# Low halves of pair 1 and of late keys on GpSimd, causal mask of the row maxima on TensorE, a new order of events

**Trace summary.** The page is one execution under the profiler, slowest core; times in us unless marked ns, Lnnn a source line. Parts: engine busy times, 40 slices in busy tenths (PEclk is TensorE's granted clock), DMA queues, the critical chain, the costliest instruction groups (busy, mean ns, idle before and its releaser), DMA issues.

```text
span 156.2 us, 2347 instructions; the slowest of 8 cores (154.7 to 156.4 us)
## 1 busy us (share of the span) xinstructions
PE 143.7 (92%) x754; PEld 95.1 (61%) x754; DVE 116.7 (75%) x283; ACT 75.4 (48%) x107; POOL 59.7 (38%) x59
## 2 busy tenths in 40 slices
PE   4979999854999999999999999999999999999982
PEld 4954767543785657746548535756578564758442
DVE  0494888899696789988737858889739558998841
ACT  3008896963568661505166553462545228428130
POOL 3005200007950795019830089999715910000000
PEclk9999999998699999999999999999999999999999
DMA  3899402043020220000000200020000000000000
GB/s 52 242 293 318 157 6 67 0 99 103 21 48 4 67 66 1 0 6 0 0 0 0 59 14 0 0 67 0 0 0 4 0 0 4 0 19 0 0 0 17
DMA packets 3757, 6.78 MB, mean 43 GB/s; under 512 B 665, under 2 KB 1314, under 8 KB 3746
## 3 DMA queue, kind: packets, MB, share of 16 engines
q1 hardware_dynamic: 3746, 6.64, 16.1%
HBM read 3.85 MB, written 0.13 MB: 26 GB/s over the span
## 4 chain that ended last, share of the span: by engine, by line
PE 66%; DVE 19%; ACT 6%; DMA 5%; issue 2%; SPq 1%; DVEq 0%
PE od L876 17%; PE st L863 9%; DVE part L652 9%; PE st L864 8%; PE free L815 7%; PE free L793 4%; DMA x_sb<-in_x 3%; PE free L885 3%; PE od L900 2%; DMA q_hh<-q_hh 2%; PE free L840 2%; ACT xnT L445 2%; DVE k_hl L639 2%; DVE junk L659 2%; ACT q_hh L458 2%
## 5 line engine op out<-in xcount | busy, mean ns | idle before, releaser
L427 POOL TENSOR_TENSOR acc<-acc,pT 128x1024 f32<-128x1024 f32 (+7 forms) x29 | 46.2, 1595 | 34.3 <-PE od L876 25.5
L511 ACT ACTIVATE pT<-st 128x1024 f32<-128x1024 f32 (+1 forms) x32 | 31.1, 974 | 36.0 <-PE st L864 35.7
L863 PE MATMUL st<-q_hh,k_hl 128*128 128x512 f32 (+4 forms) x96 | 33.6, 355 | 1.6 <-DVE q_lm L623 1.6
L864 PE MATMUL st<-q_lm,k_h 65*128 65x512 f32 (+4 forms) x96 | 30.4, 342 | 0.0
L876 PE MATMUL od<-pT,v_sb 128*64 128x512 f32 (+7 forms) x176 | 30.3, 467 | 0.0
L652 DVE TENSOR_REDUCE part<-free 128x1 f32<-128x512 f32 x35 | 23.6, 688 | 5.9 <-PE free L815 5.4
L815 PE MATMUL free<-k_hl,q_hh 128*128 128x512 f32 (+1 forms) x54 | 23.5, 459 | 2.3 <-DMA q_hh<-q_hh 2.1
L863 PEld LDWEIGHTS st<-q_hh,k_hl 128*128 128x128 f32 x96 | 18.2, 190 | 10.2 <-issue 4.3
L864 PEld LDWEIGHTS st<-q_lm,k_h 65*128 65x128 f32 x96 | 18.2, 190 | 2.0
L876 PEld LDWEIGHTS od<-pT,v_sb 128*64 128x64 f32 x176 | 10.9, 136 | 13.1 <-issue 10.5
L815 PEld LDWEIGHTS free<-k_hl,q_hh 128*128 128x128 f32 x54 | 10.1, 191 | 10.6 <-issue 3.6
(11 more groups left out here) (147 smaller groups left out, 196.1 us busy)
## 6 DMA issues: line engine op xcount, KB each, us to landing
k_h<-k_hl SPq DMA_DIRECT2D x16, 128.0 KB, 2.3
x_sb<-in_x SPq DMA_DIRECT2D x4, 256.0 KB, 8.0
w_sb<-in_w1b SPq DMA_DIRECT2D x1, 580.5 KB, 8.5
w_sb<-in_w SPq DMA_DIRECT2D x1, 576.0 KB
wq_sb<-in_wq SPq DMA_DIRECT2D x2, 256.0 KB, 7.0
wo_sb<-in_wo SPq DMA_DIRECT2D x1, 512.0 KB, 9.8
q_hh<-q_hh SPq DMA_DIRECT2D x2, 256.0 KB, 3.4
wkvg_sb<-in_wkvg SPq DMA_DIRECT2D x1, 264.0 KB, 6.2
```

What stands on the lines that cost most here:

```text
L427: pool.tensor_tensor(total, total, probs(u)[:, :, at:at + w], ALU.add).then_inc(pool_added, 1)
L511: nc.scalar.activation(probs(u)[:, :, lo:], st[u % 2][:, :, lo:], ACT.Exp, scale=SCALE).then_inc(exp_ready, 1)
L863: mm(dst, k_hl[:, kv, keys], q_hh[:, kv, cols], start=True, stop=False)
L864: last = mm(dst, k_h1[:, kv, keys], q_lm[:, kv, cols], start=False, stop=True)
```

**Starting point.**

| what | value |
|---|---|
| median of 3 runs | 158.35 us (157.67 to 159.38) |
| profiled execution, own time | 159.0 us |
| its span on the slowest core | 156.2 us |
| TensorE busy | 143.7 us, 92% |
| VectorE busy | 116.7 us, 75% |
| ScalarE busy | 75.4 us, 48% |
| GpSimd busy | 59.7 us, 38% |
| chain that ended last | PE 66%, DVE 19%, ACT 6%, DMA 5% |

**Task.**

```python
xn = _layernorm(x)
q, k, v = xn @ Wq.T, xn @ Wk.T, xn @ Wv.T                 # 16, 4, 4 heads of 64
scores = einsum('bhqd,bhkd->bhqk', q, k) * HEAD_DIM**-0.5 + causal
attn = softmax(scores) @ v @ Wo.T
shared = gelu(xn @ sw1 + sb1) @ sw2 + sb2
probs = softmax(xn @ gate_w + gate_b); combine = top-2 of probs, others 0
routed = sum over e of combine_e * (gelu(xn @ w1_e + b1_e) @ w2_e + b2_e)
out = x + attn + routed + shared
```

**Patch.**

- The low parts of Q1.0, Q1.1, K0.2 and K0.3 are subtracted by GpSimd, two halves each. For that ScalarE copies the whole bank into a tile `whole` after its two high copies; the bank is free after that copy.
- The causal mask of the row maxima is added by TensorE: after the last chunk's matmul, a matmul of the identity with the mask (256 columns, both in fp32r) accumulates into the same bank, and VectorE does a plain maximum for all chunks. There are 32 such matmuls.
- The ring of probabilities has eight homes; the two new ones are the storage of `wq_sb` and `w1_sb`.
- The layer norm of the core's own rows has its own chain (L0), ahead of the first chunk's (L1).
- GpSimd follows the list of events too, and the list is another sequence.

```diff
-LNCHUNKS = ((-1, 0), (1,), (2, 3))
-LNPARTS = (slice(0, NO + CH), slice(NO + CH, NO + 2 * CH), slice(NO + 2 * CH, XT))
-LNDVE = 2
-NP = 6
+LNCHUNKS = ((-1,), (0,), (1,), (2, 3))
+LNPARTS = (slice(0, NO), slice(NO, NO + CH), slice(NO + CH, NO + 2 * CH), slice(NO + 2 * CH, XT))
+LNDVE = 3
+NP = 8
...
+POOL_LOWS = (("Q", 1, 0), ("Q", 1, 1), ("K", 0, 2), ("K", 0, 3))
...
-    L0 X-1 L1 X0 Q0.0 Q0.1 K0.0 Q0.2 Q0.3 J0.0 I0.0 G X1 M0.0.0.0 M0.1.0.0 M0.0.1.0 F0 M0.1.1.0 M0.0.2.0 F1
-    K0.1 M0.1.2.0 F2 J0.1 M0.0.3.0 M0.1.3.0 F3 M0.0.2.1 V0.0 M0.1.2.1 M0.0.3.1 V0.1 F4 I0.1 M0.1.3.1 T I0.2
-    R0.0 R0.1 K1.0 I0.3 Q1.0 Q1.1 I1.0 S0.0 V1.0 L2 S0.1 J1.0 I1.1 S1.0 M1.0.0.0 A0 M1.1.0.0 K1.1 M1.0.1.0 J1.1
-    V1.1 S1.1 M1.1.1.0 S2.0 M1.0.2.0 X2 M1.1.2.0 S2.1 M1.0.3.0 M1.1.3.0 M1.0.2.1 S3.0 A1 X3 M1.1.2.1 S3.1
-    M1.0.3.1 K0.2 A2 V2.0 M1.1.3.1 P0 R1.0 S4.0 J0.2 V2.1 R1.1 S4.1 C K0.3 A3 M2.0.4.0 S5.0 A4 S5.1 M2.1.4.0
...
+    L0 L1 X-1 Q0.0 Z1 L2 X0 Q0.1 K0.0 W J0.0 I0.0 Q0.2 Q0.3 G M0.0.0.0 X1 M0.1.0.0 M0.0.1.0 M0.1.1.0 F0 I0.1
+    K0.1 M0.0.2.0 J0.1 Q1.0 M0.1.2.0 M0.0.3.0 M0.1.3.0 F1 F2 M0.0.2.1 F3 F4 I0.2 M0.1.2.1 M0.0.3.1 M0.1.3.1
+    I0.3 V0.0 R0.0 T R0.1 Q1.1 I1.0 V0.1 L3 S0.0 V1.0 K1.0 S0.1 K1.1 J1.0 V1.1 S1.0 M1.0.0.0 S1.1 J1.1 S2.0
+    M1.1.0.0 M1.0.1.0 M1.1.1.0 Z2 M1.0.2.0 S2.1 M1.1.2.0 S3.0 M1.0.3.0 X2 M1.1.3.0 S3.1 M1.0.2.1 S4.0 I1.1
+    M1.1.2.1 S4.1 A0 Z3 M1.0.3.1 A1 M1.1.3.1 K0.2 V2.0 J0.2 B1 B2 A2 P0 C R1.0 B3 R1.1 V2.1 A3 X3 M2.0.4.0 S5.0
+    M2.1.4.0 A4 S5.1 A5 M2.0.5.0 K0.3 M2.1.5.0 P1 P2 M2.0.6.0 M2.1.6.0 M2.0.7.0 J0.3 P3 M2.1.7.0 M2.0.4.1 S6.0
+    M2.1.4.1 M2.0.5.1 S6.1 M2.1.5.1 S7.0 M2.0.6.1 A6 V3.0 M2.1.6.1 B4 B6 M2.0.7.1 P4 M2.1.7.1 M2.0.4.2 B7
+    M3.0.4.0 S7.1 M2.1.4.2 M2.0.5.2 M2.1.5.2 M2.0.6.2 S8.0 M2.1.6.2 S8.1 M2.0.7.2 S9.0 S9.1 M2.1.7.2 M2.0.6.3
+    P5 A7 P6 M2.1.6.3 M2.0.7.3 P7 A8 M2.1.7.3 B8 B9 A9 R2.0 P8 R2.1 D0 P9 B11 N0 S10.0 V3.1 B12 S10.1 B13 S11.0
...
+            if u in FIRST:
+                return acc[:, g % 2]
+            n = RING.index(u) % NP
+            if n < NP - 2:
+                return pT[:, n]
+            return wq_sb[:, :, :] if n == NP - 2 else w1_pad[:, 0:2 * W].rearrange("p (e c) -> p e c", e=2)
...
+                if kind == "Z":
+                    if e[1] == 1:
+                        pool.wait_ge(ln_step, LN * LNDVE)
+                    else:
+                        pool.wait_ge(ln_pool, 6)
+                    if lows:
+                        pool.wait_ge(pool_low, 2 * lows)
+                    normalise(e[1])
+                    zs += 1
...
+                if kind in "IJ" and origin(e) in POOL_LOWS:
+                    _, p, c = e
+                    copied = qh_ready if kind == "I" else kh_ready
+                    after = q_copies(origin(e)) if kind == "I" else 2 * nth(origin(e))
+                    pool.wait_ge(whole_ready, WHOLES.index(origin(e)) + 1)
+                    pool.wait_ge(copied, after)
+                    pool.wait_ge(xn_pool, zs)
                     if n:
                         pool.wait_ge(pool_added, n)
-                    total = acc[:, g % 2, :, lo:W]
-                    pool.tensor_tensor(total, total, probs(u)[:, :, at:at + w], ALU.add).then_inc(pool_added, 1)
-                    n += 1
+                    for eo in range(2):
+                        rows, there = slice(HD * eo, HD * eo + HD), slice((1 - eo) * HD, (1 - eo) * HD + HD)
+                        if lows or eo:
+                            pool.wait_ge(pool_low, 2 * lows + eo)
+                        if kind == "I":
+                            pool.tensor_tensor(
+                                by_block(q_lm[0:HD, 2 * p + eo, :], slice(2 * c, 2 * c + 2)),
+                                whole[rows].rearrange("p (h b i) -> p h b i", h=2, i=QB),
+                                by_block(q_hh[rows, 2 * p + eo, :].bitcast(f32), slice(2 * c, 2 * c + 2)),
+                                ALU.subtract).then_inc(pool_low, 1)
+                        else:
+                            pool.tensor_tensor(k_hl[there, 2 * p + eo, W * c:W * c + W], whole[rows],
+                                                      k_hl[rows, 2 * p + eo, W * c:W * c + W].bitcast(f32),
+                                                      ALU.subtract).then_inc(pool_low, 1)
+                    lows += 1
...
+            def whole_copy(e):
+                if e in POOL_LOWS:
+                    if WHOLES.index(e):
+                        act.wait_ge(pool_low, 2 * WHOLES.index(e))
+                    nc.scalar.activation(whole[:, :], bank(e), ACT.Copy).then_inc(whole_ready, 1)
+
             nc.scalar.preload_act_table_set("sqrt_and_others")
+            act.wait_ge(consts, 7)
+            nc.scalar.activation(ident_r[:, :], ident[:, :], ACT.Copy).then_inc(mask_ready, 1)
             for e in ORDER:
...
+                if kind == "W":
+                    act.wait_ge(masks_in, 16)
+                    nc.scalar.activation(mask_r[:, :], all_masks[:, 0:MK], ACT.Copy).then_inc(mask_ready, 1)
...
                         normalise(range(NO), xno)
+                    if k == 1:
                         normalise(chunk(0), x_sb[:, NO:NO + CH, :])
...
-                    if k < len(chunks) - 1:
-                        nc.vector.reduce_max(dst, bank(e)[:, 0:w], AX.X).then_inc(pre_used, 1)
-                    else:
-                        if n == 1:
-                            dve.wait_ge(consts, 8)
-                            dve.wait_ge(masks_in, 16)
-                        if n > 1:
-                            dve.wait_ge(pre_used, n - 1)
-                        nc.vector.tensor_tensor_reduce(out=junk[:, 0:w], in0=bank(e)[:, 0:w],
-                                                       in1=score_mask[:, 2 * MK - w:], scale=1.0, scalar=NEG,
-                                                       op0=ALU.add, op1=ALU.max, accum_out=dst).then_inc(pre_used, 1)
+                    nc.vector.reduce_max(dst, bank(e)[:, 0:w], AX.X).then_inc(pre_used, 1)
                     if b % 4 == 3 and k == len(chunks) - 1:
                         dve.wait_ge(pre_used, n)
...
-                    pe.wait_ge(kl_ready, nth(("K", p, k)))
-                    mm(bank(e)[:, 0:w], q_hh[:, 2 * p + eo, P * b:P * b + P], k_hl[:, 2 * p + eo, W * k:W * k + w],
-                       start=True, stop=True).then_inc(pre_done, 1)
+                    pe.wait_ge(*low_done(("K", p, k)))
+                    last = mm(bank(e)[:, 0:w], q_hh[:, 2 * p + eo, P * b:P * b + P], k_hl[:, 2 * p + eo, W * k:W * k + w],
+                              start=True, stop=k < len(max_chunks(b)) - 1)
+                    if k == len(max_chunks(b)) - 1:
+                        if e == MASKS[0]:
+                            pe.wait_ge(mask_ready, 2)
+                        last = mm(bank(e)[:, w - MK:w], ident_r[:, :], mask_r[:, :], start=False, stop=True)
+                    last.then_inc(pre_done, 1)
```

More of the change, by code:

```diff
@@ L119 @@
[L119 to L128, removed]
@@ new lines @@
+    M3.1.4.0 K1.2 S11.1 S12.0 S12.1 J1.2 O0 M3.0.5.0 M3.1.5.0 S13.0 B14 S13.1 M3.0.6.0 M3.1.6.0 S14.0 M3.0.7.0
+    S14.1 M3.1.7.0 S15.0 M3.0.4.1 D1 P10 P11 P12 P13 N1 B15 M3.1.4.1 M3.0.5.1 S15.1 S16.0 S16.1 O1 M3.1.5.1
+    M3.0.6.1 S17.0 M3.1.6.1 S17.1 M3.0.7.1 S18.0 K1.3 B16 M3.1.7.1 M3.0.4.2 S18.1 P14 P15 J1.3 M3.1.4.2
+    M3.0.5.2 M3.1.5.2 S19.0 M3.0.6.2 M3.1.6.2 S19.1 S20.0 M3.0.7.2 M3.1.7.2 S20.1 M3.0.6.3 S21.0 B17 M3.1.6.3
+    M3.0.7.3 A18 B18 M3.1.7.3 S21.1 A19 A20 P16 P17 R3.0 S22.0 R3.1 S22.1 B19 Y0 S23.0 B20 S23.1 A21 S24.0
@@ L131 @@
+    S24.1 Y1 S25.0 S25.1 P18 B21 B22 A22 P19 B24 B25 P20 P21 P22 B26 P23 P24 P25 S26.0 S26.1 Y2 B27 Y3 S27.0
+    S27.1 S28.0 S28.1 D2 S29.0 B28 S29.1 S30.0 N2 S30.1 Y4 S31.0 S31.1 S32.0 B29 A31 O2 B30 S32.1 S33.0 B31 A32
+    S33.1 P26 B32 S34.0 S34.1 A33 S35.0 S35.1 P27 P28 A34 P29 P30 B33 P31 D3 A35 B34 P32 P33 N3 P34 P35 O3
 """)
@@ L134 @@
 assert [e[1:] for e in KINDS["X"]] == [(c,) for c in range(-1, NC)]
+assert [e[1] for e in KINDS["B"]] == SUMMED
 assert [e[1] for e in KINDS["P"]] == [e[1] for e in KINDS["S"] if e[2]] == list(range(NU))
@@ L142, in nth, with low, low_count, origin @@
     return KINDS[e[0]].index(e) + 1
+def low(e):
+    return ({"Q": "I", "K": "J"}[e[0]], *e[1:])
+def low_count(e):
+    same = [x for x in ORDER if x[0] in "IJ" and (origin(x) in POOL_LOWS) == (e in POOL_LOWS)]
+    return same.index(low(e)) + 1
+def origin(e):
+    return ({"I": "Q", "J": "K"}[e[0]], *e[1:])
 def q_copies(e):
@@ L150, in release @@
 def release(e):
+    if e in POOL_LOWS:
+        return ORDER.index(e)
     return ORDER.index(({"Q": "I", "K": "J", "D": "N"}.get(e[0], e[0]), *e[1:]))
@@ L163, in placed @@
             banks[e] = [4 + (STEPS[e[1]][0] if e[0] == "P" else e[1]) % 2]
-        elif e[0] in "LANTBIJ":
+        elif e[0] in "LANTBIJWZ":
             continue
@@ L181 @@
 BANKS, BEFORE = placed()
+WHOLES = [e for e in ORDER if e in POOL_LOWS]
```

(97 more changed lines are left out.)

9 lines of the change are left out of this document (3 added, 6 removed).

**Estimate beforehand.** It took TensorE as busiest, its path broken by waits for operands and for VectorE's reading of the maxima's banks. 158.35 - 3.0 (VectorE) - 3.0 (hole, clock) - 0.2 (own rows) + 3.8 (masks) = 155.95, about 156.0 us, range 152.0 to 160.2.

**Effect.** The edit saved 5.0% of the run time.

The kernel took 150.49 us (150.3 to 150.69) against 158.28 us, a ratio of 0.950 (95% interval 0.945 to 0.956): 7.8 us faster.

The account below looks back on a forecast made before the run.

Parts of the forecast that it names:

- VectorE's relief: VectorE loses eight low-part halves (5.5 us) and 32 accumulator reads (2.6 us), 8.1 us busy; 3.0 us estimated to reach the end.
- one run of 4.28 us of maxima: At 61.6 us in the chain before, maxima alone run over VectorE; the saved busy time pays only in such places.
- the hole and the clock: TensorE's idle time before 40 us and the 0.82 clock after: 2.0 us and 1.0 us recovered, 3.0 us.
- 2.6 us of accumulator reads: VectorE's 32 accumulator reads in the row maxima go away, 2.6 us of the 8.1 us busy time saved.
- the late duplication of the queries of pair 1: Queries made late, duplication landing 3.72 us after 34.3 us; the new order makes Q1.0 during the first maxima.
- the own rows' chain: Separate layer norm chain for the core's own rows: query projection starts sooner, but not the keys; 0.2 us gained.
- its strongest way to the slower side: Hole moves behind GpSimd's slower halves, masks' 3.8 us stay, only 1.5 us recovered: 160.6 us; slower by over 1%, chance 0.20.
- The mask matmuls' cost: TensorE gets 32 mask matmuls of 256 columns, about 0.12 us each: 3.8 us added, nearly all on the path.
- GpSimd and ScalarE had room: ScalarE's four copies and GpSimd's eight halves (about 10 us) fall on engines with room, yet may delay a key chunk or sum.
- a window of one core at 0.82: Stretch after 40 us in the kernel before, clock granted at 0.82: 1.4 us of lost speed, 1.0 us estimated recovered.

**Why the prediction was on the right side and too small.**

It forecast a gain of 2.4 us, to 156.0 us (152.0 to 160.2); the kernel took 150.49 us, 7.8 us less than before and outside the range.

**The main cause.** What the time fell by is above all VectorE's four low parts that GpSimd now makes, in an order that lets them pay. Given back to VectorE in the new order, they cost 5.1 us of the 7.8 (ratio 0.982 instead of 0.950, about 1.2 us of doubt). They stood in VectorE's queue ahead of the low half of the first keys of group 1, for which TensorE had nothing else to do: with them back it stood for 2.1 us, and on most cores the clock fell to its lower level of 1.2 GHz behind the hole. With them on GpSimd that hole is 0.43 us and the clock stays at 1.00. About 4 of the 5.1 us are work and waiting, about 1 is the clock: cores that kept a clock of 0.995 or more had spans of 152.0 us with the low halves back and of 148.0 us in the kernel after (medians).

**The step that failed: VectorE's relief was sized by a guess at its share of the chain.** The prediction let 3.0 us of 8.1 us of saved busy time reach the end, since it saw one run of 4.28 us of maxima. The runs show 5.1 us for the low halves alone, out of 5.5 us of busy time; part of that is the hole and the clock, which the prediction had as another term. The larger miss is the mask. With the causal mask back on VectorE the kernel is 1.6 us slower, and its 32 matmuls, measured by issuing each twice, cost 3.2 us; if leaving them out saves as much as adding them costs, the mask's relief of VectorE is worth 4.8 us gross, out of 2.6 us of accumulator reads. The prediction counted only those reads, and about 1 us of them as reaching the end (their share of its 3.0), so it had the mask as a net loss of 2.8 us where it is a net gain of 1.6 us. That is 4.4 us of the 5.5 us by which the forecast was off.

Busy time was the wrong measure for it. In the kernel before, masked maxima of 256 columns start 0.58 us apart (24.95 and 25.53 us), in the kernel after plain ones let the next start after 0.34 us (25.71 and 26.05 us), and both are busy for 0.42 us. So a masked maximum holds VectorE's queue for 0.24 us more, three times the 0.08 us of its read; for 32 that is up to 7.7 us, an estimate from these starts.

The page before also had a sign for the low halves: VectorE was 19% of the chain, 29.7 us (15% on the core with the longest span), and on that core 7.57 of 8 us busy in the very window in which TensorE was idle for 3.45 us.

**A second step failed: the hole was laid to the order.** The prediction named the late duplication of the queries of pair 1 as what had to be moved, and gave the new order 3.0 us for the hole and the clock and 0.2 us for the own rows' chain. The new order with both movings of work undone gained 1.1 us (ratio 0.993), and its trace has a hole of 2.0 us again, now for the keys' low half. In the kernel before, that low half was ready only 1.0 us ahead of TensorE's start (37.10 against 38.09 us), so the duplication by itself cost about 1 us of the 2.1 us. Moving the queries up in the old list, with the first keys of pair 1 moved behind their values, gained nothing: 160.5 us against 158.3 us, with a wait of 3.0 us for the keys' low half; as that edit made the keys later too, it does not price the queries alone. The profile names the releaser that came last; a second one stood right behind it.

**What the terms hid: they are not additive.** Both movings of work in the old order made the kernel slower, 164.5 us (ratio 1.039). The order alone gives 1.1 us, the movings alone cost 6.1 us, both give 7.8 us. About 3.2 of the 6.1 us are the mask matmuls. In the old order the two query parts also follow each other through one tile, and GpSimd needs 2.63 us for the two halves of each: ScalarE waited 1.65 us for it. TensorE's wait ahead of the maxima of group 1 stayed (2.76 us, until 38.02 us; 38.09 us in the kernel before); by the times it was for the duplication. The share of each in the loss is not shown. The new order projects the first query part at 20 us, so that GpSimd, idle for 7.25 us before, makes its halves from 23.7 us on, and the second at 28.4 us; there the trace shows no wait of ScalarE or TensorE for GpSimd. The prediction had this delay by GpSimd as its strongest way to the slower side (160.6 us), gave no condition for it, and did not follow either list far enough to see that the new one leaves GpSimd the time.

**What held.** The mask matmuls' cost: 3.8 us forecast, 3.2 us measured (about 1.2 us of doubt). It was right that these lie on the path, and right that GpSimd and ScalarE had room: both are busier by 10.5 and 2.6 us and neither has a large share of the chain. The hole and the low clock behind it did close as forecast (TensorE 7.44 of 8 us busy instead of 4.55, clock 1.00 instead of 0.82), but by VectorE's relief together with the order, not by the order.

**The clock.** The prediction took 1.4 us from a window of one core at 0.82. That was nominal and of one core: cores at 1.00 in the same execution of the kernel before have spans of 154.7 to 155.4 us, the others 155.8 to 156.4 us, so the clock was worth about 1 us there. That the idle stretch brings the low clock is shown in the kernel with the new order and both movings of work undone: nine idle matmuls in its hole of 2.0 us kept the clock at 1.00 in that stretch, and the spans came to 152.5 to 153.4 us, as on those few cores that had kept the clock without them (152.5 to 153.2 us), against 154.0 to 155.3 us on most others. The Trainium skill, in "TensorE: Matmul & The Clock Gate", section "What's actually happening", has these two levels of 1.2 and 2.4 GHz and ties the lower one to an idle TensorE; the trace agrees (0.50 from 40.0 us on, after an idle stretch from 35.4 to 37.4 us).

**What stays open.** The eight homes for probabilities and the separate chain of the own rows were not timed by themselves; they are within the 1.1 us of the order alone, whose list runs the last scores so far ahead of their products with the values that it needs the eight. Queries moved up and nothing else was not run. The split of the low halves' 5.1 us into work and clock comes from spans of cores and not from a time, and that leaving out the mask matmuls saves as much as adding them costs is taken, not measured.

**What to carry to other kernels.**

Look at the window where the busiest engine is idle and read how full each other engine is there: work taken from one that is full in it pays far more than its mean load says (here about 4 us of 5.5 us of busy time, and 1 us of clock). Size what an instruction holds up by the distance between starts in its queue, not by its busy time: the masked maximum held its queue for 0.58 us and not for 0.42. Before crediting a hole to the releaser that the profile names, ask what the next one is and when it would have come; here it came 1.0 us earlier. Moving work to a slower engine and giving it an early start are one change and not two: the order alone was worth +1.1 us, the moved work alone -6.1 us, together 7.8 us.

**What was new of the hardware.**

A hole of 2.0 us, the same on every core, left most cores at the lower clock for a stretch (0.50 from 40.0 to 46.4 us on one) and spared others in the same execution (1.00 throughout); which core was hit changed from execution to execution. Filling it with matmuls of no use kept the clock at 1.00 from 32 to 48 us. Here the fill had to write to a bank that nobody waited for: put into the bank in question, the same nine matmuls ran behind the wait, mostly at the lower clock, 3.85 us instead of 2.25 us, and the kernel was 0.5% slower than without them (ratio 0.998 against 0.993).

Two maxima of VectorE with the same busy time of 0.42 us, one plain and one with a mask added and its result read from the accumulator, let the next one start after 0.34 and 0.58 us.
